# A recommendation tower on one core: layers of eight tiles computed four tiles at a time, later tiles' layers moved up, a shorter gather ring

## The edit

The layers and the pair transposes of tiles 2 to 9 run for two groups of four tiles in place of four groups of two; the transposes of products stay at two tiles. So the layer matmuls of these tiles have 512 moving columns in place of 256, and the layers of tiles 2 and 3 (and of 6 and 7) come after those tiles' group is whole. The layers of a group are spread up to the tile where the next group ends. The first-layer matmuls of tiles 10 and 11 move from behind the last burst of tile 13 to tile 12, the second-layer ones to tile 13; those of tiles 12 and 13 move up likewise by some places. `dense_col` and `hidden` grow with the group, and the ring of gathered groups shrinks from 8 to 5.

```diff
-E_RING = 8
+E_RING = 5
-GROUPS = [2, 2, 2, 2, 2, 2, 2, 1, 1]
+ROW_GROUPS = [2, 2, 2, 2, 2, 2, 2, 1, 1]
+GROUPS = [2, 4, 4, 2, 2, 1, 1]
+DENSE_AT = [0, 4, 0, 4, 6, 0, 1]
+DENSE_RING = 8
...
-    for g, e in enumerate(g_last[:G - 3]):
-        after[e + 1, 0] += rows_of(g)[:2]
-        after[e + 1, 1] += rows_of(g)[2:]
+    for g, e in enumerate(g_last[:G - 4]):
+        for r in rows_in_group[g]:
+            after[r_last[r] + 1, 0] += rows_of(r)[:2]
+            after[r_last[r] + 1, 1] += rows_of(r)[2:]
         after[e + 1, 2] += pairs_of(g)[:1]
         after[e + 1, 3] += pairs_of(g)[1:]
-        if g == G - 4:
-            break
         layers = layer1_of(g) + layer2_of(g) + layer3_of(g)
-        start, end = BURSTS * (e + 2), BURSTS * (g_last[g + 1] + 1) + 2
+        start, end = BURSTS * (e + 2), BURSTS * (g_last[g + 1] + 1) + (2 if g < G - 5 else 1)
         for n, part in enumerate(layers):
             after[divmod(start + (end - start) * n // len(layers), BURSTS)].append(part)
+    for r in rows_in_group[G - 4][:-1]:
+        after[r_last[r] + 1, 0] += rows_of(r)[:2]
+        after[r_last[r] + 1, 1] += rows_of(r)[2:]
+    after[LAST - 3, 0] += rows_of(rows_in_group[G - 4][-1])
+    after[LAST - 3, 1] += pairs_of(G - 4)
+    after[LAST - 3, 2] += layer1_of(G - 4)[:2]
+    after[LAST - 3, 3] += layer1_of(G - 4)[2:]
...
-        out = {(LAST - 2, i): some(2) for i in range(BURSTS - 1)}
+        out = {(LAST - 2, i): some(1) + l2_a[i:i + 1] + some(1) for i in range(BURSTS - 1)}
...
-        x = place(LAST - 1, early) + some(1) + l1_a[:1] + rows_b[:1] + some(1) + l1_a[1:2] + rows_b[1:2]
-        x += turn(LAST - 1, 0) + l1_a[2:3] + rows_b[2:3] + some(1) + l1_a[3:] + rows_b[3:] + turn(LAST - 1, 1) + some(2)
-        x += l2_a[:1] + pairs_b[:1] + some(2) + turn(LAST - 1, 2) + l2_a[1:] + pairs_b[1:2] + some(2)
-        x += turn(LAST - 1, 3) + layer3_of(a) + left[taken[0]:] + pairs_b[2:]
+        x = place(LAST - 1, early) + some(1) + layer3_of(a) + rows_b[:1] + some(2) + rows_b[1:2] + turn(LAST - 1, 0) + some(1)
+        x += pairs_b[:1] + some(1) + rows_b[2:3] + turn(LAST - 1, 1) + some(2) + pairs_b[1:2] + some(1) + rows_b[3:]
+        x += turn(LAST - 1, 2) + left[taken[0]:]
         taken[0] = len(left)
-        x += place(LAST - 1, placed(len(early))) + turn(LAST - 1, 4)
+        x += place(LAST - 1, placed(len(early))) + pairs_b[2:] + turn(LAST - 1, 3) + l1_b[:2] + turn(LAST - 1, 4)
...
-        dense_col = sb("dense_col", [P, 3, BLOCK, P])
+        dense_col = sb("dense_col", [P, DENSE_RING, P])
-        hidden = sb("hidden", [P, M1 + M2, WIDE])
+        hidden = sb("hidden", [P, M1 + M2, GROUP_WIDE])
```

More of the change, by code:

```diff
@@ L79, in dlrm_kernel @@
     PC = PAIRS // CH
-    assert PC * CH == PAIRS and PC <= P and sum(GROUPS) == TILES and B == P * TILES
+    assert PC * CH == PAIRS and PC <= P and sum(GROUPS) == sum(ROW_GROUPS) == TILES and B == P * TILES
     NH = len(HOT)
@@ L131, in dlrm_kernel @@
     group_of = [g for g, w in enumerate(GROUPS) for _ in range(w)]
+    r_first = [sum(ROW_GROUPS[:r]) for r in range(len(ROW_GROUPS))]
+    r_last = [r_first[r] + ROW_GROUPS[r] - 1 for r in range(len(ROW_GROUPS))]
+    row_group_of = [r for r, w in enumerate(ROW_GROUPS) for _ in range(w)]
+    rows_in_group = [[r for r in range(len(ROW_GROUPS)) if group_of[r_first[r]] == g] for g in range(len(GROUPS))]
+    GROUP_WIDE = max(GROUPS) * P
     BURSTS = 4
@@ L196, in last_copied @@
         on_dve = sum(f in LAST_ON_DVE for f in features)
-        return on_dve, len(features) - on_dve
+        return on_dve, len(features) - on_dve, features[-1]
     def ending():
@@ L213, in ending @@
         a, b, c = G - 4, G - 3, G - 2
-        rows_b, pairs_b, l1_a, l2_a = rows_of(b), pairs_of(b), layer1_of(a), layer2_of(a)
-        rows_c, pairs_c, l1_b, l2_b = rows_of(c), pairs_of(c), layer1_of(b), layer2_of(b)
+        rows_b, pairs_b, l2_a = rows_of(rows_in_group[b][-1]), pairs_of(b), layer2_of(a)
+        rows_c, pairs_c, l1_b, l2_b = rows_of(rows_in_group[c][-1]), pairs_of(c), layer1_of(b), layer2_of(b)
         l1_c, l2_c = layer1_of(c), layer2_of(c)
@@ L218, in ending @@
         place = lambda t, which: [("place", t, which)]
-        out = {(LAST - 2, i): some(2) for i in range(BURSTS - 1)}
+        out = {(LAST - 2, i): some(1) + l2_a[i:i + 1] + some(1) for i in range(BURSTS - 1)}
         early = placed(0)
-        x = place(LAST - 1, early) + some(1) + l1_a[:1] + rows_b[:1] + some(1) + l1_a[1:2] + rows_b[1:2]
-        x += turn(LAST - 1, 0) + l1_a[2:3] + rows_b[2:3] + some(1) + l1_a[3:] + rows_b[3:] + turn(LAST - 1, 1) + some(2)
-        x += l2_a[:1] + pairs_b[:1] + some(2) + turn(LAST - 1, 2) + l2_a[1:] + pairs_b[1:2] + some(2)
-        x += turn(LAST - 1, 3) + layer3_of(a) + left[taken[0]:] + pairs_b[2:]
+        x = place(LAST - 1, early) + some(1) + layer3_of(a) + rows_b[:1] + some(2) + rows_b[1:2] + turn(LAST - 1, 0) + some(1)
+        x += pairs_b[:1] + some(1) + rows_b[2:3] + turn(LAST - 1, 1) + some(2) + pairs_b[1:2] + some(1) + rows_b[3:]
+        x += turn(LAST - 1, 2) + left[taken[0]:]
         taken[0] = len(left)
-        x += place(LAST - 1, placed(len(early))) + turn(LAST - 1, 4)
+        x += place(LAST - 1, placed(len(early))) + pairs_b[2:] + turn(LAST - 1, 3) + l1_b[:2] + turn(LAST - 1, 4)
         out[LAST - 2, BURSTS - 1] = x
[L228 to L232, removed]
+        out[LAST - 1, 0] = place(LAST, range(UNITS - units_to[BLOCKS - 1])) + l1_b[2:3]
+        out[LAST - 1, 1] = l1_b[3:]
+        out[LAST - 1, 2] = []
+        x = l2_b[:1] + rows_c[:1] + turn(LAST, 0) + l2_b[1:] + rows_c[1:2] + pairs_c[:1] + turn(LAST, 1)
+        x += layer3_of(b) + rows_c[2:3] + pairs_c[1:2] + rows_c[3:] + turn(LAST, 2) + pairs_c[2:] + l1_c[:1]
+        x += turn(LAST, 3) + l1_c[1:3] + turn(LAST, 4)
         out[LAST - 1, BURSTS - 1] = x
         g = G - 1
-        for i in range(BURSTS):
-            out[LAST, i] = []
-        out[LAST, 1] = l1_c[3:]
+        out[LAST, 0], out[LAST, 1], out[LAST, 2], out[LAST, 3] = [], l1_c[3:], [], []
         tail = [("wide1", g, 0), ("last_rows", g, 0), ("last_rows", g, 1), ("last_copy", g, 0), ("last_copy", g, 1)]
@@ L291, in dlrm_kernel @@
         picked = sb("picked", [P, PICK_RING, NH, WIDE])
-        gram = sb("gram", [P, C * BLOCK * QUAD])
+        gram = sb("gram", [P, C * max(ROW_GROUPS) * QUAD])
         pairs_row = sb("pairs_row", [P, J, PAIRS])
-        pairs_col = sb("pairs_col", [P, CH, BLOCK, J, QUAD])
-        dense_col = sb("dense_col", [P, 3, BLOCK, P])
+        pairs_col = sb("pairs_col", [P, CH, max(GROUPS), J, QUAD])
+        dense_col = sb("dense_col", [P, DENSE_RING, P])
         w1_dense = sb("w1_dense", [P, N1])
@@ L301, in dlrm_kernel @@
         b2_sb = sb("b2_sb", [P, M2])
-        hidden = sb("hidden", [P, M1 + M2, WIDE])
+        hidden = sb("hidden", [P, M1 + M2, GROUP_WIDE])
         y_sb = sb("y_sb", [P, TILES])
-        zeros = sb("zeros", [P, 2 * P], mybir.dt.bfloat16)
+        zeros = sb("zeros", [P, P], mybir.dt.bfloat16)
         h1, h2 = hidden[:, 0:M1, :], hidden[:, M1:M1 + M2, :]
@@ L316, in dlrm_kernel @@
         stage = [flat[name][0:KR, n * chunks[i] * D:(n + 1) * chunks[i] * D] for i, (name, n) in enumerate(rooms)]
-        w1_second = flat["hidden"][:, M1 * WIDE:M1 * WIDE + N1]
-        assert M2 * WIDE == N1
+        w1_second = flat["hidden"][:, M1 * GROUP_WIDE:M1 * GROUP_WIDE + N1]
+        assert M2 * GROUP_WIDE >= N1
         turn_ps = ctx.enter_context(nc.psum_tensor("turn_ps", [P, BANK], F32))
@@ L381, in gram_of @@
         def gram_of(g):
-            return gram[:, 0:C * GROUPS[g] * QUAD].rearrange("p (f k q) -> p f k q", f=C, q=QUAD)
+            return gram[:, 0:C * ROW_GROUPS[g] * QUAD].rearrange("p (f k q) -> p f k q", f=C, q=QUAD)
         def unit_ids(u):
@@ L552, in rows @@
             def rows(g, fill):
-                w = GROUPS[g] * QUAD
+                w = ROW_GROUPS[g] * QUAD
                 per = P // w
                 if fill[0] == 0:
-                    pe.wait_ge(gram_taken, 2 * (g_last[g] + 1))
+                    pe.wait_ge(gram_taken, 2 * (r_last[g] + 1))
                 if g == 0 and fill[0] == 0:
@@ L569, in pairs @@
                 w = GROUPS[g] * QUAD
-                if c == 0:
-                    wait_taken(pe, use_at["rows", g, FILLS[-1]])
-                    wait_taken(pe, use_at["rows", g, FILLS[-2]])
+                for fill in FILLS:
+                    if c == min(k for k in range(CH) if last_copied(k)[2] >= fill[0]):
+                        wait_taken(pe, use_at["rows", rows_in_group[g][-1], fill])
                 b = take_bank(use_at["pairs", g, c])
@@ L590, in layer1 @@
                 nc.tensor.matmul(mlp_ps[b][:, 0:n], w1_dense[:, m * P:(m + 1) * P],
-                                 dense_col[:, g % 3, 0:GROUPS[g], :].rearrange("p k s -> p (k s)"),
+                                 dense_col[:, DENSE_AT[g]:DENSE_AT[g] + GROUPS[g], :].rearrange("p k s -> p (k s)"),
```

(18 more changed lines are left out.)

## The computation

```python
# 2048 samples, 26 sparse features, 128 elements per vector
e  = stack([tbl_f[ids[:, f]] for f in range(26)], axis=1)      # gathered rows, B x 26 x 128
sd = einsum('bfd,bd->bf', e, dense)                            # each feature with the dense vector
ss = einsum('bfd,bgd->bfg', e, e)                              # each pair of features
z  = concatenate([dense, sd, ss[:, iu, ju]], axis=1)           # iu, ju: upper triangle, k=1
h  = concatenate([z, dense], axis=1)                           # B x 607
h  = maximum(h @ W_top1 + b_top1, 0)                           # 512 wide
h  = maximum(h @ W_top2 + b_top2, 0)                           # 256 wide
y  = h @ W_top3                                                # B x 1, all fp32
```

## The kernel as it stood

| | |
|---|---|
| time, median of 3 runs | 399.72 us (398.12 to 402.05) |
| the profiled execution | 398.28 us, its span 396.5 us |
| TensorE matmul busy | 358.0 us (90%) |
| TensorE weight load busy | 324.5 us (82%) |
| GpSimd busy | 267.2 us (67%), last gather begins at 357.1 us |
| VectorE, ScalarE busy | 226.0 us, 182.1 us |
| last turn of a gathered group | 374.5 us |
| granted TensorE clock, mean | 0.987 |

### Its profile

How to read it: one execution, slowest core, us unless ns; L and a number is a source line. 1 busy time by engine, 2 the same in 40 slices (tenths; PEclk the granted TensorE clock), 3 DMA queues, 4 the chain that set the end, 5 groups by cost and what they waited for, 6 DMA issues and landing times.

```text
span 396.5 us, 13967 instructions
## 1 busy us (share of the span) xinstructions
PE 358.0 (90%) x6221; PEld 324.5 (82%) x6221; DVE 226.0 (57%) x323; ACT 182.1 (46%) x507; POOL 267.2 (67%) x290
## 2 busy tenths in 40 slices
PE   0758879996999999999999999999999899998876
PEld 0657869996899999899889989998889778786876
DVE  3899788895856588346634573556445553112040
ACT  3595463445135362355534553555345626435332
POOL 3777777777777777777777777777777777770000
PEclk9999999998999999999999999999999999999699
DMA  7999753434233233333423133233442221110000
GB/s 195 251 249 253 136 124 93 137 86 113 67 91 91 77 94 78 78 87 91 84 81 89 53 90 81 67 86 86 83 88 57 61 57 55 53 56 15 0 3 2
DMA packets 24475, 36.07 MB, mean 91 GB/s; under 512 B 6909, under 2 KB 18173, under 8 KB 24417
## 3 DMA queue, kind: packets, MB, share of 16 engines
q1 hardware_dynamic: 14930, 15.16, 17.9%
q0 software_dynamic: 9024, 18.50, 17.1%
q10 hardware_dynamic: 462, 1.54, 1.4%
HBM read 35.16 MB, written 0.01 MB: 89 GB/s over the span
## 4 chain that ended last, share of the span: by engine, by line
PE 65%; POOL 20%; issue 8%; DMA 3%; ACT 3%; DVE 1%
POOL rows_in L488 20%; PE pick_ps L527 11%; PE pick_ps L529 10%; PE mlp_ps L594 10%; PE gram_ps L546 9%; PE turn_ps L510 7%; PE mlp_ps L610 6%; PE mlp_ps L590 4%; PE mlp_ps L575 3%; DMA rows_in<-tbl,ids_sb 2%; PE mlp_ps L563 2%; DMA ids_sb<-ids 1%; PE mlp_ps L621 1%; ACT pairs_row L694 1%; ACT vecs L865 1%
## 5 line engine op out<-in xcount | busy, mean ns | idle before, releaser
L488 POOL DMA_INDIRECT rows_in<-tbl,ids_sb x282 | 266.4, 945 | 90.0 <-issue 83.5
L731 DVE TENSOR_TENSOR hots<-id_rows,row_of 125x1024 fp32r<-125x1024 int32 (+1 forms) x145 | 167.9, 1178 | 94.4 <-PE pick_ps L529 93.1
L527 PE MATMUL pick_ps<-hots,tab_hi 125*128 125x256 f32 x558 | 160.7, 318 | 17.7 <-DVE hots L731 17.3
L529 PE MATMUL pick_ps<-hots,tab_lo 125*128 125x256 f32 x558 | 142.7, 285 | 0.0
L527 PEld LDWEIGHTS pick_ps<-hots,tab_hi 125*128 125x128 f32 x558 | 107.7, 193 | 21.8 <-issue 18.4
L529 PEld LDWEIGHTS pick_ps<-hots,tab_lo 125*128 125x128 f32 x558 | 108.2, 194 | 0.8
L865 ACT COPY vecs<-turn_ps 128x128 f32<-128x128 f32 (+3 forms) x140 | 61.6, 521 | 53.1 <-PE turn_ps L510 51.8
L510 PE MATMUL turn_ps<-ident,rows_in 128*128 128x128 f32 x298 | 49.5, 286 | 10.4 <-DMA rows_in<-tbl,ids_sb 5.8
L546 PEld LDWEIGHTS gram_ps<-vecs 128*26 128x26 f32 x4096 | 44.0, 103 | 17.1 <-issue 4.4
L546 PE MATMUL gram_ps<-vecs 128*26 128x26 f32 x4096 | 53.4, 191 | 5.0 <-issue 1.8
L594 PE MATMUL mlp_ps<-pairs_col,w_pairs 117*128 117x256 f32 (+1 forms) x192 | 45.2, 372 | 0.0
(11 more groups left out here) (54 smaller groups left out, 179.4 us busy)
## 6 DMA issues: line engine op xcount, KB each, us to landing
id_rows<-id_columns SPq DMA_DIRECT2D x32, 256.0 KB
rows_in<-tbl,ids_sb POOLq DMA_INDIRECT x282
rows_in<-dense SPq DMA_DIRECT2D x16, 64.0 KB
vecs<-tbl SPq DMA_DIRECT2D x2, 448.0 KB
w_pairs<-W_top SPq DMA_DIRECT2D x3, 234.0 KB
w_pairs<-tbl SPq DMA_DIRECT2D x1, 560.0 KB
hidden<-tbl SPq DMA_DIRECT2D x1, 560.0 KB
w_sb<-W_top SPq DMA_DIRECT2D x1, 512.0 KB
```

The costliest lines, as they stand in the source:

```text
L488: nc.gpsimd.indirect_dma_start(rows_in[:, k % E_RING, i, :], None, tables[f], bass.IndirectOffsetOnAxis(ap=ids_sb[:, t * F + f:t * F + f + ...
L527: nc.tensor.matmul(out, tab_hi[0:KR, chunk_at[i] + c, :], hots[0:KR, a % HOT_RING, k, :], start=(c == 0), stop=False)
L529: mm = nc.tensor.matmul(out, tab_lo[0:KR, chunk_at[i] + c, :], hots[0:KR, a % HOT_RING, k, :], start=False, stop=(c == chunks[i] - 1))
L731: nc.vector.tensor_tensor(hots[0:KR, a % HOT_RING, 0:w, :], id_rows[0:KR, u % ID_RING, at:at + WIDE].unsqueeze(1).to_broadcast([KR, w, WIDE]),
```

## Timing with the edit

The edit cost 4.5% of the run time.

| | before | after |
|---|---|---|
| time, median of 4 runs | 399.67 us (398.12 to 402.05) | 417.74 us (416.64 to 419.40) |
| span of the profiled execution | 396.5 us | 414.8 us |
| TensorE matmul busy | 358.0 us | 360.7 us |
| TensorE waiting for gathered rows | 5.8 us | 16.6 us |
| GpSimd waiting for a turn (a free ring place) | 2.1 us, at most 0.3 | 19.8 us, at most 9.5 |

The ratio of the times is 1.045 (95% interval 1.0387 to 1.0513): the changed kernel is slower by 18 us.

What follows compares the result with a forecast made beforehand. The prediction took GpSimd's gathers and TensorE together to bound the kernel. Its terms, +12.6 us wait, -3.7 pairs, -2 vanished waits and -2 fewer bubbles, summed to about +5 us: 404.5 us, range 399 to 409.

Steps and rivals of the forecast that it cites:

- layers packed behind a timetable of gathers: Tiles 11 and 12: the 11 us of deferred layers still follow there, after TensorE has waited for gathers.
- 12.6 were forecast: Tiles 6 to 10: TensorE, with work deferred, waits for gathers some 12.6 us, counted as +12.6 us.
- the small savings: TensorE: 512-column layer matmuls save nearly nothing over 256-column ones; six pair-transpose chunks fall away, -3.7 us.
- I see no place where a ring of five would stop it: GpSimd's gathers: the smaller ring would nowhere stop their issue, one each 1.25 us; no cost counted.
- the gather timetable, taken as fixed: All 282 gathers: rows arrive on a fixed timetable, one gather each 1.25 us, that the change leaves alone.
- -2 for fewer bubbles at the end: End of the kernel: fewer bubbles, counted as -2 us.
- -2 for waits near 291 to 312 us that vanish: TensorE near 291 to 312 us: waits there vanish, counted as -2 us.

## Looking back

### Why the prediction was right in direction and too small

The change made the kernel 18 us slower, 417.74 us against 399.67 us. The forecast was slower, by 5 us (404.5 us, 399 to 409). The main cause was forecast, in its way and nearly in its size; what it left out, the effect of a ring of five and a cost of the new order at the end, made the change far dearer.

**Main cause, as forecast: layers packed behind a timetable of gathers.** GpSimd issues one gather each 1.25 us, and nothing in the change can make that faster. Before the change TensorE was 2 us behind the gathers when it turned (transposed) tile 11's fourth group of gathered rows. With groups of four, the layers of tiles 2 and 3 and later of 6 and 7 are put off until their group is whole; TensorE runs ahead, meets the gathers and stands still: its waits for gathered rows rose from 5.8 to 16.6 us in all, by 10.8 us where 12.6 were forecast, most of it in tiles 7 and 8. The put-off layers then come in one dense stretch in tiles 11 and 12. From the turn of tile 11's fourth group to that of tile 13's TensorE took 54.1 us after the change and 41.7 us before: 12.4 of the 18.3 us of longer span arise there, of which 9.9 us are the layers of two more tiles and 1.7 us the picks between them (11 us were forecast). The experiment that ties this to the late group: with tiles 2 to 5 alone in a group of four the kernel took 405.1 us, with tiles 6 to 9 alone 412.4 us, both on the ring of five and with the dense load moved, though both do the same kind and amount of wide work. Of the two groups, the one whose layers are left over when TensorE is held at tiles 11 to 13 is the dear one. On that same ring and load order, both groups of four took 419.4 us and all layers in twos 410.5 us: 8.9 us for the grouping. The rest of the way to the 399.9 us of the kernel before on the same chip is the ring of five and the new order.

**Right: the small savings.** That 256-column fp32 matmuls were bound by columns was right: layers of four tiles took 23.1 us of busy time where two times two tiles took 24.2, and counted from start to start a first-layer part of four tiles took 3.03 us where two of two tiles took 3.08. Pair chunks kept their 0.6 us, and six of them fell away, 3.7 us; TensorE only waited longer for it.

**The step that failed first: "I see no place where a ring of five would stop it".** The row that the forecast read, with waits of GpSimd of at most 0.3 us, tells how the ring of eight did and not what five places would do, and the SyncE queue's waits weren't read. The ring is also used by the loads of dense rows, in that queue, which already waited once for 18.6 us on the ring of eight. With five places the load for tile 1 waits for the first turn at about 29 us, and the id columns behind it in the same queue leave at 30.7 us in place of 16.0. That delays TensorE's picks and turns, and GpSimd stalls 5.3 us; so the gather timetable, taken as fixed, moved by 5.9 us. The ring of five alone in the kernel before cost 8.2 us (406.8 against 398.6 us, ratio 1.0209, 1.014 to 1.0279). In that kernel and in the changed one TensorE is 4.3 us late at tile 11's fourth group.

**The step that failed second: "-2 for fewer bubbles at the end".** The new order of the last tiles alone, with twos and a ring of eight, cost 0.7% (402.5 against 399.4 us). One of the waits at the end grew rather than shrank: the last tile's first-layer matmuls wait 1.04 us for VectorE's copy of the pairs in the changed kernel, 0.31 us before (first row: before; second: after).

```profile
385.74 1.16 PE L639 MATMUL pick_ps<-pairs_col,w_pairs 117*128 117x128 f32 x8 [0.31 <-DVE pairs_col L780]
```

```profile
402.48 1.72 PE L653 MATMUL pick_ps<-pairs_col,w_pairs 117*128 117x128 f32 x8 [1.04 <-DVE pairs_col L795]
```

**A smaller term that failed: "-2 for waits near 291 to 312 us that vanish".** Those waits of 0.29, 0.56 and 1.38 us did vanish, but two others came between the same turns: 1.39 us for a gather and 1.10 us for ScalarE's copy of the pairs, so the idle time went from 2.2 to 2.5 us.

**How the sum compares.** The forecast lacked 13.4 of the 18.3 us by which the span grew. In its terms TensorE would turn tile 11's fourth group 2.1 us earlier, take 9 us more from there to tile 13's, and 2 us less behind it. Measured were 4.3 us later, 12.4 us more and 1.6 us more. So 6.4 us of the miss stand before tile 11, where the gathers came 5.9 us late, 3.4 us in the stretch of the put-off layers and 3.6 us behind it.

This says where the time stands, not what each part would give back. With only the dense load moved out of the way at the start, the changed kernel didn't get faster (419.4 us), although its gathers were issued 4.9 us earlier. There 2.0 us of the 4.9 reached tile 13, because TensorE met a late gather (a wait of 3.15 us) and then a slow stretch, and the last 16 us ran at a granted clock of 0.54, where the kernel with tiles 6 to 9 alone in a group of four did the same 60 instructions in 11 us at 1.00. So the ring's cost is shown in the kernel before, and its share in the changed kernel stays open. What stays open too is when the clock falls at the end: kernels with the same tail had it or not.

**A long stall that cost nothing.** GpSimd's longest stall, 9.5 us near 350 us, comes from the ring too, but the last group had landed some 14 us before TensorE turned it at 390 us.

### What to carry to other kernels

When one engine runs on another's timetable, ask at each point how far it lies behind that timetable: work put off from a stretch with little slack is not given back by cheaper work there, it turns into waiting first and into a late dense stretch afterwards. A ring's size is felt by every queue that writes into it; look for a load in an in-order queue that begins to wait on the ring, and for what stands behind it. Price a bundle of changes part by part, as here the part that looked harmless cost 8 us alone.

### What the runs showed of the hardware

Gathers landed late beside a large load. A gather mostly landed about 2.4 us after its issue (gather 244 of the kernel before was issued at 309.65 us and its group turned at 312.14 us after a wait). The three waits of over 3 us for gathers in the changed kernel ended 2.6 to 5.8 us after the issue of an id-column load of 256 KB; two of them (the SyncE queue's load, then TensorE's turn):

```profile
178.70 0.37 SPq L435 DMA_DIRECT2D id_rows<-id_columns  x1
...
206.92 0.37 SPq L435 DMA_DIRECT2D id_rows<-id_columns  x1
```

```profile
184.47 1.11 PE L523 MATMUL turn_ps<-ident,rows_in 128*128 128x128 f32 x4 [3.53 <-DMA rows_in<-tbl,ids_sb]
...
212.75 1.12 PE L523 MATMUL turn_ps<-ident,rows_in 128*128 128x128 f32 x4 [6.10 <-DMA rows_in<-tbl,ids_sb]
```

Those turns came 5.8 us after the loads' issue, and an id-column load takes 5.0 us from issue to landing (median of 32 in the changed kernel). The DMA packets of its trace show the same for all gathers from the 41st on: the 40 that were issued within 1 us of such a load's issue landed 4.5 us after their own (median; 2.3 to 6.2), the 93 that were issued over 5 us behind one such load and over 3 us ahead of the next landed after 2.2 us (at most 3.2). The Trainium skill, page "DMA: Bandwidth & Descriptors", section "Rules for kernel authors", says that streams issued from SP, ACT and GpSimd run on the same 16 DMA engines and interleave; the waits here agree with that, but no run took an id-column load away, so it isn't proved. An engine that is behind its gathers hides this; one that has caught up pays for such a meeting with a wait, of 3.5 and 6.1 us above.

A wait of 3 us was followed by slow matmuls: after the 3.15 us wait of the kernel with the dense load moved, pick matmuls took 0.41 us for about 3 us, and 0.28 us again later. In its last 16 us the granted clock was 0.54, near the lower of TensorE's two levels (1.2 and 2.4 GHz), and the same work took 5 us longer than at 1.00.
